# Expert stage of a routed decoder layer: normalising a tile one slot after its statistics instead of two, and scattering it back one slot later instead of two

## The chip, the cores and the metric

The kernel runs on one core of one Trainium2 chip. The metric is the device time of one execution in microseconds (us). A core has a matrix engine (TensorE, PE in the profile), VectorE (DVE), ScalarE (ACT), GpSimd (POOL) and SyncE (SP). They run side by side and meet only through semaphores.

## The reference, cut to what matters

```python
x = _layernorm(x + parameter_attention(x))
x = _layernorm(x + cross_attention(x, ctx_768))
logits = x @ Wr + br                      # 8 experts
idx = argmax(logits); gate = softmax(logits)[idx]
out = 0
for ei in range(8):
    h = gelu(x @ W1[ei] + b1[ei])         # 128 -> 512
    y = h @ W2[ei] + b2[ei]               # 512 -> 128
    out = out + y * (gate * (idx == ei))
x = _layernorm(x + out)                   # (x - mean) / sqrt(var + eps), over 128 columns
```

There are 2048 tokens of 128 float32 values. Each token goes to one expert of eight.

## The kernel before

The first two stages (attention over parameter tokens, then cross-attention in 16 tiles of 128 tokens) end with a routing step: GpSimd scatters each token's row, with its gate and its token number, into a region of DRAM that belongs to its expert (L500). The change doesn't touch them.

The expert stage works on `TILES = 16 + 7 = 23` tiles of 128 rows, each of one expert. Every engine has its own stream of 23 slots, six of them (`U = 6`) to a round. `tiles(engine, slot)` writes out slots 0 to 5, runs slots 6 to 17 as two turns of a hardware loop with six slots in its body, and writes out slots 18 to 22. Instructions of one engine are issued in the written order, and a wait holds back everything that stands behind it on that engine. For tile t:

- SyncE loads 128 rows into `xs[t % 6]`, once VectorE has copied the token numbers out of that buffer (`token_ok`, L412).
- TensorE transposes the rows (L882), multiplies by W1 (L889, eight instructions) and by W2 (L898, eight instructions). It works up to two tiles ahead: `project` waits for `yb_ok` of tile t-2, which frees the PSUM bank.
- ScalarE copies the transposed rows and applies the gelu (L1067, L1074).
- VectorE adds the bias ("bias", L1421), computes gate * y + x ("residual", L1429), copies the token numbers out ("token", L1433), takes `bn_stats` ("stats", L1437), `bn_aggr` ("aggregate", L1403), adds eps ("eps", L1407), and normalises ("norm", L1411). It also copies the 644 columns of weights of the tile four ahead ("weights copy", L1399). An expert's number is read ahead of each such copy (L1394).
- GpSimd raises variance + eps to the power -1/2 ("power", L539), and scatters the tile's 128 rows to the output by their token numbers ("scatter", L530, an indirect DMA).

Between them the last steps of a tile form a chain over two engines: eps (VectorE) -> power (GpSimd) -> norm (VectorE) -> scatter (GpSimd). Buffers `r3`, `mv3`, `ve3`, `rs3` have three copies, `ot` (what is scattered) six.

In slot t VectorE's order before is: bias(t), aggregate(t-1), weights copy(t+4), eps(t-1), residual(t), token(t), norm(t-2), stats(t). GpSimd's order in its slot t is: scatter(t-2), power(t). SyncE ends the kernel when all scatters have landed (L419).

Of the kernel before, what the change touches and what calls it, by code (L numbers as in the profile page):

```python
# [19 lines left out]
def build_program(nc, x, ctx, key, value, wq, wk, wv, wo, bo, w1, b1, w2, b2, wr, br, out):  # L20
# [5 lines left out]
    H = INNER // DH  # L26
    HP = H // 2
    E, _, F = w1.shape
    T = B * L
    NT = T // P  # L30
# [5 lines left out]
    U = 6  # L36
    TILES = NT + E - 1
    ROUNDS = -(-TILES // U)
    LAST = TILES - U * (ROUNDS - 1)
# [15 lines left out]
    with es:  # L55
# [220 lines left out]
        def wait(eng, s, n):  # L276

            if not isinstance(n, int) or n > 0:
                eng.wait_ge(s, n)

        def waits_apart(eng, *waits):


            counts = [n if isinstance(n, int) else eng.to_reg(n) for _, n in waits]
            eng.wait_ge(const_ok, 1)
            for (s, _), n in zip(waits, counts):
                wait(eng, s, n)

        def tiles(eng, slot):

            for u in range(U):
                slot(0, u)
            with eng.Fori(1, ROUNDS - 1) as i:
                for u in range(U):
                    slot(i, u)
            for u in range(LAST):
                slot(ROUNDS - 1, u)
# [49 lines left out]
        def ahead(i, u, n):  # L347

            if isinstance(i, int) and U * i + u + n >= TILES:
                return None  # L350
            return i + (u + n) // U, (u + n) % U

        def back(i, u, n):

            return (i, u - n) if u >= n else (i - 1, u - n + U)
# [67 lines left out]
        def _(pl):  # L423
# [80 lines left out]
            def slot(p, s, last=False):  # L504
                if not (isinstance(p, int) and p == 0):
                    scatter(p - 1, s - 1)
                x1t_copy(p + 2, s)
                rstd(p)
# [4 lines left out]
            for s in range(4):  # L513
                slot(s, s)
            with pl.Fori(1, NT // 4 - 1) as i:
                for s in range(4):
                    slot(4 * i + s, s)
            slot(NT - 4, 0, last=True)
            slot(NT - 3, 1, last=True)
            rstd(NT - 2)  # L520
# [6 lines left out]
            def scatter_out(i, u):  # L527

                waits_apart(pl, (o3_ok, U * i + u + 1))
                g.indirect_dma_start(out=of,  # L530
                                     out_offset=bass.IndirectOffsetOnAxis(ap=token[:, u, :].bitcast(U32), axis=0),
                                     in_=ot[:, u, :], in_offset=None, bounds_check=last_token,
                                     oob_is_err=False).then_inc(out_ok[u], 16)

            def slot(i, u):
                if not (isinstance(i, int) and U * i + u < 2):
                    scatter_out(*back(i, u, 2))
                pl.wait_ge(ve3_ok, U * i + u + 1)
                g.tensor_tensor(rs3[:, u % 3, :], ve3[:, u % 3, :], minus_half[:, 0:1], ALU.pow).then_inc(rs3_ok, 1)  # L539

            tiles(pl, slot)
            scatter_out(ROUNDS - 1, LAST - 2)
            scatter_out(ROUNDS - 1, LAST - 1)


# [546 lines left out]
        def _(dve):  # L1092
# [86 lines left out]
            def split_ctx(n, slot):  # L1179
                dve.wait_ge(ctxt_ok, n + 1)  # L1180
                if not (isinstance(n, int) and n < 2):
                    dve.wait_ge(kz_ps, OPEN + 8 * (2 * n - 5) + 7)
                v.tensor_copy(ctxt_hi[:, slot, :], ctxt[:, slot, :]).then_inc(ctxt_hi_ok, 1)
                dve.wait_ge(ctxt_hi_ok, n + 1)
                v.tensor_tensor(ctxt_lo[:, slot, :], ctxt[:, slot, :], ctxt_hi[:, slot, :].bitcast(F32), ALU.subtract
                                ).then_inc(ctxt_lo_ok, 1)
# [93 lines left out]
            def slot(p, s, n, last=False):  # L1280
                first = isinstance(p, int) and p == 0

                def z_at(which):

                    mine = [(at, g) for at, g in places(s, last) if shared(g)]
                    if mine:
                        at, g = mine[which]
                        z_part(OPEN + 8 * p + at, kz_of(at), (s // 2 + g[0]) % 2, g)

                maxes(p + 1)  # L1290
                if not first:
                    read_ranks(p - 1)
                subtract_max(p + 1)
                if isinstance(p, int) and p == PADDED:
                    dve.wait_ge(count_ps, 1)
                    v.tensor_tensor(pad_at[:, :], rank_bank[0:1, :], region_base[0:1, :], ALU.add
                                    ).then_inc(pad_at_ok, 1)
                z_at(0)
                if not first:
                    finish_row(p - 1, (s - 1) % 2)  # L1300
                sums(p + 1)
                add_x1(p)
                reciprocals(p + 1)
                stats2(p)
                if s % 2 == 1:
                    z_at(1)
                norm2(p, s)
                normalise(p + 1)
                if s % 2 == 0:
                    z_at(1)  # L1310
                if s % 2 == 0 and not last:
                    split_ctx(n + 2, (s // 2) % 2)
                if last and s == 1:
                    maxes(NT - 1)
                    subtract_max(NT - 1)
                choose(p)
# [76 lines left out]
            def expert_load(i, u):  # L1393
                return dve.value_load(expert_of[0:1, bass.ds(U * i + u, 1)], min_val=0, max_val=E - 1)  # L1394

            def expert_copy(i, u, e):

                wait(dve, h_ok, FC * (U * i + u - U + 1))
                v.tensor_copy(ew[:, u, :], ew_all[:, bass.ds(e, 1), :]).then_inc(ew_ok, 1)  # L1399

            def scales3(i, u):
                waits_apart(dve, (st3_ok, U * i + u + 1))
                v.bn_aggr(mv3[:, u % 3, :], st3[:, u % 3, :]).then_inc(mv3_ok, 1)  # L1403

            def add_eps3(i, u):
                dve.wait_ge(mv3_ok, U * i + u + 1)
                v.tensor_tensor(ve3[:, u % 3, :], mv3[:, u % 3, 1:2], eps[:, 0:1], ALU.add).then_inc(ve3_ok, 1)  # L1407

            def norm3(i, u):
                dve.wait_ge(rs3_ok, U * i + u + 1)  # L1410
                v.tensor_scalar(ot[:, u, :], r3[:, u % 3, :], mv3[:, u % 3, 0:1], rs3[:, u % 3, :],  # L1411
                                ALU.subtract, ALU.mult).then_inc(o3_ok, 1)

            def slot(i, u):

                t, b = U * i + u, u % 2
                after = ahead(i, u, 4)
                if after:
                    e = expert_load(*after)
                dve.wait_ge(y_ps, t + 1)  # L1420
                v.tensor_tensor(yb[:, b, :], bank[4 + b][:, 0:D], ew[:, u, F + FC:EW], ALU.add).then_inc(yb_ok, 1)  # L1421
                if not (isinstance(i, int) and t < 1):
                    scales3(*back(i, u, 1))
                if after:
                    expert_copy(*after, e)
                if not (isinstance(i, int) and t < 1):
                    add_eps3(*back(i, u, 1))
                dve.wait_ge(yb_ok, t + 1)
                v.scalar_tensor_tensor(r3[:, u % 3, :], yb[:, b, :], xs[:, u, GATE:GATE + 1], xs[:, u, 0:D],  # L1429
                                       ALU.mult, ALU.add).then_inc(r3_ok, 1)  # L1430
                if not (isinstance(i, int) and i == 0):
                    dve.wait_ge(out_ok[u], 16 * i)
                v.tensor_copy(token[:, u, :], xs[:, u, TOKEN:TOKEN + 1]).then_inc(token_ok, 1)  # L1433
                if not (isinstance(i, int) and t < 2):
                    norm3(*back(i, u, 2))
                dve.wait_ge(r3_ok, t + 1)
                v.bn_stats(st3[:, u % 3, :], r3[:, u % 3, :]).then_inc(st3_ok, 1)  # L1437

            for u in range(4):
                expert_copy(0, u, expert_load(0, u))  # L1440
            tiles(dve, slot)
            scales3(ROUNDS - 1, LAST - 1)
            add_eps3(ROUNDS - 1, LAST - 1)
            norm3(ROUNDS - 1, LAST - 2)
            norm3(ROUNDS - 1, LAST - 1)


# [21 lines left out]
```

## Time and profile before

| | |
|---|---|
| median of 3 runs | 307.21 us (307.14 to 307.68) |
| profiled execution | 307.45 us, of which its span (first to last instruction) 305.6 us |
| mean granted TensorE clock | 0.977 |
| busy share of the span | PE 92%, DVE 73%, ACT 70%, POOL 29% |
| expert stage | from about 247.9 us (first rows landed) to the end |
| first and last scatter start | 257.78 us, 301.12 us |

Shares over the whole span say little here, as the long cross-attention stage dominates them. The expert stage has to be read by itself. "Busy" leaves out waits, register instructions and the time in which an engine's sequencer prepares an instruction; the chain of waits calls such time "issue", or by the sequencer's name (DVEq, POOLq).

### The profile page before, as it was taken

How to read it: one execution, taken by the hardware profiler on the slowest of the kernel's cores; microseconds unless marked ns; L12 is line 12 of the kernel's file. 1: busy time of each engine (PE TensorE's matmuls, PEld its weight loads, DVE VectorE, ACT ScalarE, POOL GpSimd, SP SyncE). 2: the span in 40 equal slices, each digit the busy share in tenths (PEclk: the TensorE clock that was granted, in tenths of full speed). 3: DMA queues.
4: the chain of work that ended last, by engine and by line, in shares of the span. 5: the costliest groups of instructions: out<-in, count | busy, mean ns of one | idle time of the engine just before them, and what ended most of it. 6: DMA issues, size and time to landing. Idle time of an engine off the chain costs nothing.

```text
span 305.6 us, 7257 instructions
## 1 busy us (share of the span) xinstructions
PE 282.4 (92%) x2203; PEld 225.7 (74%) x2206; DVE 223.4 (73%) x740; ACT 214.5 (70%) x536; POOL 88.3 (29%) x148
## 2 busy tenths in 40 slices
PE   8899999999999999999999999999787699999950
PEld 3699998768679679679668678678554369999940
DVE  2367767466978978978968978978995637887870
ACT  2966378699986987978968978978745246666620
POOL 3014462000022022022022022112203204887884
PEclk9999999999999999999999999999999599999995
DMA  7999201000000000000000000000171021222110
GB/s 211 238 357 292 73 0 28 0 0 2 13 12 10 16 9 21 6 9 22 3 9 9 0 9 9 0 11 10 47 225 32 20 54 34 67 55 55 45 35 7
DMA packets 20172, 15.69 MB, mean 51 GB/s; under 512 B 4029, under 2 KB 17247, under 8 KB 20144
## 3 DMA queue, kind: packets, MB, share of 16 engines
q1 hardware_dynamic: 18896, 13.20, 15.7%
q0 software_dynamic: 1248, 2.14, 2.2%
q8 instruction: 15, 0.25, 0.3%
q14 instruction: 13, 0.11, 0.1%
HBM read 10.56 MB, written 5.22 MB: 52 GB/s over the span
## 4 chain that ended last, share of the span: by engine, by line
PE 67%; DVE 11%; issue 7%; POOL 6%; ACT 3%; DMA 1%; DVEq 1%; POOLq 1%; SPq 0%
PE b L738 9%; PE b L773 9%; PE b L689 6%; PE b L697 5%; PE b L690 5%; PE b L691 4%; PE b L699 4%; PE b L698 4%; PE b L750 4%; PE b L602 4%; POOL out L530 2%; PE b L889 2%; PE b L898 2%; POOL kp_all L539 1%; PE b L552 1%
## 5 line engine op out<-in xcount | busy, mean ns | idle before, releaser
L345 ACT ACTIVATE z_all<-b 64x256 f32<-64x256 f32 x192 | 72.5, 377 | 6.7 <-PE b L699 3.4
L500 POOL DMA_INDIRECT routed_rows<-row,posi x16 | 16.8, 1048 | 119.7 <-DVE posi L1278 119.3
L995 ACT ACTIVATE kp_all<-b 128x512 f32<-128x512 f32 x64 | 38.2, 597 | 18.5 <-PE b L691 16.5
L689 PE MATMUL b<-ctxt_hi,a_hi 96*128 96x256 f32 x128 | 39.8, 311 | 0.0
L690 PE MATMUL b<-ctxt_lo,a_hi 96*128 96x256 f32 x128 | 36.2, 282 | 0.0
L691 PE MATMUL b<-ctxt_hi,a_lo 96*128 96x256 f32 x128 | 36.0, 281 | 0.0
L1074 ACT ACTIVATE kp_all<-b,kp_all 128x128 f32<-128x128 f32 x92 | 26.3, 369 | 13.7 <-PE b L889 13.7
L345 DVE COPY z_all<-b 64x256 f32<-64x256 f32 x64 | 26.5, 414 | 9.3 <-PE b L699 8.5
L738 PE MATMUL b<-kp_all,x1t 128*64 128x512 f32 x128 | 31.0, 605 | 1.8 <-POOL x1t L486 1.5
L773 PE MATMUL b<-z_all,pt_sb 128*64 128x128 f32 x512 | 31.5, 276 | 0.6 <-ACT pt_sb L1016 0.3
L773 PEld LDWEIGHTS b<-z_all,pt_sb 128*64 128x64 f32 x512 | 27.7, 137 | 4.9 <-issue 2.6
L689 PEld LDWEIGHTS b<-ctxt_hi,a_hi 96*128 96x128 f32 x128 | 24.2, 189 | 8.8 <-ACT kp_all L995 6.4
L697 PE MATMUL b<-b_hi,ctxt_hi 96*128 96x512 f32 x64 | 27.6, 430 | 0.4 <-ACT z_all L345 0.4
L530 POOL DMA_INDIRECT out<-kp_all x23 | 24.1, 1048 | 7.4 <-issue 7.4
L699 PE MATMUL b<-b_hi,ctxt_lo 96*128 96x512 f32 x64 | 25.4, 397 | 0.0
L698 PE MATMUL b<-split,ctxt_hi 96*128 96x512 f32 x64 | 25.2, 394 | 0.0
L898 PE MATMUL b<-w_all,kp_all 128*128 x184 | 24.5, 276 | 0.6 <-DVE kp_all L1421 0.4
L889 PE MATMUL b<-kp_all 128*128 128x128 f32 x184 | 24.8, 278 | 0.0
L690 PEld LDWEIGHTS b<-ctxt_lo,a_hi 96*128 96x128 f32 x128 | 24.1, 189 | 0.7
L1208 DVE TENSOR_REDUCE smax<-b 128x16 f32<-128x1024 f32 x16 | 19.6, 1222 | 6.5 <-PE b L738 6.5
L691 PEld LDWEIGHTS b<-ctxt_hi,a_lo 96*128 96x128 f32 x128 | 24.1, 188 | 0.0
L898 PEld LDWEIGHTS b<-w_all,kp_all 128*128 128x128 f32 x184 | 22.4, 192 | 0.9 <-issue 0.9
(155 smaller groups left out, 594.8 us busy)
## 6 DMA issues: line engine op xcount, KB each, us to landing
routed_rows<-pad_row SPq DMA_DIRECT2D x8, 264.0 KB, 3.2
ew_all<-in_L_ffn_W SPq DMA_DIRECT2D x1, 2048.0 KB, 13.2
kp_all<-routed_rows SPq DMA_DIRECT2D x23, 66.0 KB, 1.9
x_in<-in_x SPq DMA_DIRECT2D x4, 256.0 KB, 4.6
ctx_in<-in_ctx SPq DMA_DIRECT2D x8, 96.0 KB, 2.0
z_all<-in_L_xattn_Wq SPq DMA_DIRECT2D x1, 512.0 KB, 5.2
z_all<-in_L_xattn_Wo SPq DMA_DIRECT2D x1, 512.0 KB, 8.6
ew_all<-in_L_ffn_b SPq DMA_DIRECT2D x1, 512.0 KB, 14.5
```

Source lines behind the costliest of these rows:

```text
L345: return copy(z_all[L * h2:L * (h2 + 1), q, pair, b, 2 * four:2 * four + 2, :], src, *how)
L689: mm(half, ah, ctxt_hi[:, q, :], start=True, stop=False)
L690: mm(half, ah, ctxt_lo[:, q, :], start=False, stop=False)
L691: m = mm(half, al, ctxt_hi[:, q, :], start=False, stop=True)
L697: mm(o, hi, bh, start=True, stop=False)
L698: mm(o, hi, bl, start=False, stop=False)
L699: m = mm(o, lo, bh, start=False, stop=True)
L738: m = mm(bank[half][L * b:L * (b + 1), :].rearrange("q (h k) -> q h k", k=L), x1t[:, s % 2, L * b:L * (b + 1)], kp_all[:, q, 8 * half:8 * ...
L773: m = mm(o[L * b:L * (b + 1), :], pt_sb[:, c, L * b:L * (b + 1)], z_all[:, q, j, b, c, :], start=(c == 0), stop=(c == HP - 1))
L889: m = mm(bank[2 + u % 2][:, P * c:P * (c + 1)], ew[:, u, P * c:P * (c + 1)], xst[:, u % 2, :], start=True, stop=True)
L898: m = mm(bank[4 + u % 2][:, 0:D], ht[:, u % 2, c, :], w2_all[:, bass.ds(e, 1), c, :], start=(c == 0), stop=(c == FC - 1))
L995: m = a(kp_all[:, q, 2 * g[2]:2 * g[2] + 2, :], bank.rearrange("p (c t) -> p c t", t=256), ACT.Copy)
```

## The change

VectorE's slot t becomes: bias(t), norm(t-1), residual(t), token(t), stats(t), weights copy(t+4), aggregate(t), eps(t). So all statistics of a tile are taken in its own slot, and it is normalised in the next. GpSimd's slot t becomes: scatter(t-1), power(t). After the last slot VectorE has one norm left and GpSimd one scatter. Nothing is added to or left out of the computation; the number of instructions of each kind stays.

```diff
             def slot(i, u):
-                if not (isinstance(i, int) and U * i + u < 2):
-                    scatter_out(*back(i, u, 2))
+                if not (isinstance(i, int) and U * i + u < 1):
+                    scatter_out(*back(i, u, 1))
                 pl.wait_ge(ve3_ok, U * i + u + 1)
                 g.tensor_tensor(rs3[:, u % 3, :], ve3[:, u % 3, :], minus_half[:, 0:1], ALU.pow).then_inc(rs3_ok, 1)
 
             tiles(pl, slot)
-            scatter_out(ROUNDS - 1, LAST - 2)
             scatter_out(ROUNDS - 1, LAST - 1)
...
                 v.tensor_tensor(yb[:, b, :], bank[4 + b][:, 0:D], ew[:, u, F + FC:EW], ALU.add).then_inc(yb_ok, 1)
                 if not (isinstance(i, int) and t < 1):
-                    scales3(*back(i, u, 1))
-                if after:
-                    expert_copy(*after, e)
-                if not (isinstance(i, int) and t < 1):
-                    add_eps3(*back(i, u, 1))
+                    norm3(*back(i, u, 1))
                 dve.wait_ge(yb_ok, t + 1)
                 v.scalar_tensor_tensor(r3[:, u % 3, :], yb[:, b, :], xs[:, u, GATE:GATE + 1], xs[:, u, 0:D],
                                        ALU.mult, ALU.add).then_inc(r3_ok, 1)
                 if not (isinstance(i, int) and i == 0):
                     dve.wait_ge(out_ok[u], 16 * i)
                 v.tensor_copy(token[:, u, :], xs[:, u, TOKEN:TOKEN + 1]).then_inc(token_ok, 1)
-                if not (isinstance(i, int) and t < 2):
-                    norm3(*back(i, u, 2))
                 dve.wait_ge(r3_ok, t + 1)
                 v.bn_stats(st3[:, u % 3, :], r3[:, u % 3, :]).then_inc(st3_ok, 1)
+                if after:
+                    expert_copy(*after, e)
+                scales3(i, u)
+                add_eps3(i, u)
...
             tiles(dve, slot)
-            scales3(ROUNDS - 1, LAST - 1)
-            add_eps3(ROUNDS - 1, LAST - 1)
-            norm3(ROUNDS - 1, LAST - 2)
             norm3(ROUNDS - 1, LAST - 1)
```

## Rows read from the trace of the kernel before

**Rows 1.** Busy time by stretch: start:end, length, engines' busy us, granted clock.

```profile
235.00:240.00 5.00, 1.71 (x9) 1.15 (x9) 3.21 (x24) 1.02 (x6) 1.77 (x3) 0.68 0.02 3
...
262.00:290.00 28.00, 27.73 (x242) 27.20 (x242) 23.10 (x111) 18.64 (x70) 22.38 (x28) 1.00 0.21 55
```

**Rows 2.** Chain that ended last, expert stage: start us, length us, what.

```profile
255.54 0.11 PE b L882
...
257.43 0.11 PE b L882
...
278.60 0.70 POOL out L530
```

**Rows 3.** Timeline of GpSimd, expert stage: start us, duration us, instruction.

```profile
254.59 0.60 POOL L539 TENSOR_TENSOR kp_all<-kp_all,minus_half 128x1 f32<-128x1 f32 x1 [11.91 <-DVE kp_all L1407]
...
257.78 1.35 POOL L530 DMA_INDIRECT out<-kp_all  x1 [0.71 <-issue]
...
259.92 1.10 POOL L530 DMA_INDIRECT out<-kp_all  x1 [0.18 <-issue]
...
280.59 1.03 POOL L530 DMA_INDIRECT out<-kp_all  x1 [0.36 <-issue]
281.65 0.61 POOL L539 TENSOR_TENSOR kp_all<-kp_all,minus_half 128x1 f32<-128x1 f32 x1
282.62 1.02 POOL L530 DMA_INDIRECT out<-kp_all  x1 [0.36 <-issue]
```

**Rows 4.** Timeline of VectorE: one copy in slot 4, then slot 14 and the next bias.

```profile
259.66 0.47 DVE L1399 COPY kp_all<-ew_all 128x644 f32 x1
...
280.36 0.29 DVE L1421 TENSOR_TENSOR kp_all<-b,kp_all 128x128 f32<-128x128 f32 x1 [0.35 <-issue]
...
280.69 0.50 DVE L1399 COPY kp_all<-ew_all 128x644 f32 x1
...
281.17 0.34 DVE L1429 SCALAR_TENSOR_TENSOR kp_all<-kp_all 128x128 f32<-128x128 f32 x1
...
281.49 0.34 DVE L1411 TENSOR_SCALAR kp_all<-kp_all 128x128 f32<-128x128 f32 x1
281.75 0.28 DVE L1437 BATCH_NORM_STATS2 kp_all<-kp_all 128x6 f32<-128x128 f32 x1
282.29 0.29 DVE L1421 TENSOR_TENSOR kp_all<-b,kp_all 128x128 f32<-128x128 f32 x1 [0.26 <-issue]
```

**Rows 5.** Timeline of VectorE: the first tiles.

```profile
251.60 0.29 DVE L1421 TENSOR_TENSOR kp_all<-b,kp_all 128x128 f32<-128x128 f32 x1 [3.71 <-PE b L898]
...
252.58 0.29 DVE L1437 BATCH_NORM_STATS2 kp_all<-kp_all 128x6 f32<-128x128 f32 x1
253.68 0.29 DVE L1421 TENSOR_TENSOR kp_all<-b,kp_all 128x128 f32<-128x128 f32 x1 [0.80 <-PE b L898]
...
256.65 0.34 DVE L1411 TENSOR_SCALAR kp_all<-kp_all 128x128 f32<-128x128 f32 x1
```

**Rows 6.** Timeline of all engines: the last tiles.

```profile
296.20 0.29 DVE L1437 BATCH_NORM_STATS2 kp_all<-kp_all 128x6 f32<-128x128 f32 x1
296.59 0.18 DVE L1403 BATCH_NORM_AGGREGATE kp_all<-kp_all 128x2 f32<-128x6 f32 x1
296.81 0.16 DVE L1407 TENSOR_TENSOR kp_all<-kp_all,eps 128x1 f32<-128x1 f32 x1
297.21 0.58 POOL L539 TENSOR_TENSOR kp_all<-kp_all,minus_half 128x1 f32<-128x1 f32 x1
297.83 0.41 DVE L1411 TENSOR_SCALAR kp_all<-kp_all 128x128 f32<-128x128 f32 x1 [0.86 <-POOL kp_all L539]
...
301.12 0.97 POOL L530 DMA_INDIRECT out<-kp_all  x1 [0.30 <-issue]
```

**Rows 7.** Timelines of VectorE and GpSimd: the last routing scatter and its release.

```profile
240.74 0.15 DVE L1278 CAST posi<-posf 128x1 int32<-128x1 f32 x1
...
241.70 0.97 POOL L500 DMA_INDIRECT routed_rows<-row,posi  x1 [2.20 <-DVE posi L1278]
```

## The prediction

> **What bounds the kernel now.** I first took the busy time by stretch, because shares over the whole span hide the expert stage. From 262 to 290 us TensorE is busy 27.73 of 28.00 us, VectorE 23.10 and GpSimd 22.38 [rows 1]: three engines close to one another, and a small wait on any of them can become the bound. The chain of waits says which of them it is. Early in the stage it runs along TensorE at 257.43 - 255.54 = 1.89 us a tile; it then passes to VectorE, and from the scatter at 278.60 it stays on GpSimd and its hand-offs nearly to the end [rows 2]. So I need GpSimd's and VectorE's timelines, and in them not only the durations but the gaps.
>
> In the loop, one GpSimd slot is power (0.61 us), a gap of 0.36, scatter (1.02) [rows 3]. That gap is no fixed cost. Norm(12) ends at 281.49 + 0.34 = 281.83 [rows 4], and its scatter starts at 282.62 [rows 3]: 0.79 us later. I compared scatters 4 to 16 with their norms in the same way, and all lie at 0.79 or 0.80. Scatter 0 too: norm(0) ends at 256.65 + 0.34 = 256.99 [rows 5], scatter at 257.78 [rows 3], 0.79. Where the norm was over long before, only 0.18 us stands between the power and the scatter (scatter 1) [rows 3]. So **a scatter that has to wait for VectorE starts 0.79 us after it is released**, a "lead" that the column of busy time doesn't hold. That this isn't due to the power still running in that time is seen in another place: the last routing scatter, with GpSimd idle for 2.20 us, starts at 241.70 where its release ends at 240.74 + 0.15 = 240.89, so 0.81 us later [rows 7].
>
> Today that lead costs little, since the power of the tile after next runs in it. The power of tile t waits on nothing that scatter(t-2) started, and norm(t-2) waits on a power that was over two slots ago.
>
> **The change, part by part.** No instruction is added or removed, so nothing is priced by count; only order changes. What it changes is who waits for whom. GpSimd's new order is scatter(t-1), power(t), scatter(t), and norm(t), which needs power(t), must be over before scatter(t). Between power(t) and scatter(t) nothing is left on GpSimd to do. The four steps now form a ring, once round for each tile:
>
> - scatter(t-1): 1.02 to 1.10 us [rows 3]
> - end of the scatter to the power behind it: 281.65 - (280.59 + 1.03) = 0.03 [rows 3]
> - power(t): 0.59 (0.58 to 0.61) [rows 3, 6]
> - end of the power to the norm that waits for it: 297.83 - 297.79 = 0.04 in these rows [rows 6], 0.03 or 0.04 in the other pairs; I take 0.03
> - norm(t): 0.41 in the row where it waited for the power [rows 6], 0.34 where it did not [rows 4]; the five that waited have a mean of 0.39, which I take
> - end of the norm to scatter(t): the lead, 0.79 [rows 3, 4]
>
> For the scatter I choose between two rows. VectorE's weights copy now stands behind stats. Counted from the start of norm(t-1), the residual starts about 0.33 later, stats 0.37 after that (the residual's 0.34 and a hand-off), the copy one VectorE step of 0.26 later (norm to stats, 281.49 to 281.75 [rows 4]): 0.96. The scatter starts at 0.39 + 0.79 = 1.18. The copy is then 0.22 us ahead of the scatter and overlaps its start. In the trace, scatter 1 at 259.92 has a copy 0.26 us ahead (259.66 [rows 4]) and takes 1.10 [rows 3]; the loop's scatters begin together with or before their copy and take 1.02 or 1.03. I take 1.10 with a copy (scatters 1 to 17), 1.03 without (18 to 21). So one round is 1.10 + 0.03 + 0.59 + 0.03 + 0.39 + 0.79 = 2.93 us with a copy and 2.86 without, against about 1.97 now.
>
> The Trainium skill, page "SBUF — State Buffer", section "SBUF: two separate sides", says that a float32 SBUF-to-SBUF copy on VectorE locks GpSimd out of their shared ports, so that GpSimd can't write the descriptors of its DMA until the copy is over. The rows show 0.07 us for such an overlap; by the page's rule a scatter would be held to the end of the copy, which is the first rival below.
>
> **Does VectorE keep up inside the ring?** Stats(t) end at about 0.70 + 0.29 = 0.99 after the norm's start. Aggregate and eps take from the end of stats at 296.49 to 296.97, 0.48 us [rows 6]; the copy adds at most its 0.50 [rows 4]. So eps(t) is there by 1.97, and GpSimd is free for power(t) at 0.39 + 0.79 + 1.10 + 0.03 = 2.31. The next bias starts some 0.5 us after the last instruction's start (281.75 to 282.29, with the reading of the expert's number in between [rows 4]), near 2.3, and ends before norm(t) at 2.93. VectorE has about 0.3 us to spare; the moved copy, aggregate and eps are hidden beneath GpSimd. TensorE with 1.89 us a tile also waits. It waits through `yb_ok`, and its output is needed only after 2.93, so this costs nothing. The row loads on SyncE's queue follow the token copies, six tiles ahead at the slower pace. Token(t) waits for scatter(t-6), five rounds back.
>
> **The start is earlier.** Slot 0 has the same five instructions up to stats, which end at 252.58 + 0.29 = 252.87 [rows 5], only with the copy last. Aggregate and eps follow with 0.48: 253.35. Before, they stood behind bias(1), so that the first power started at 254.59 [rows 3]. Now it starts at about 253.43 and ends at 254.03. Bias(1) ends at 253.68 + 0.29 = 253.97 [rows 5], in time. Norm(0) ends at 254.06 + 0.39 = 254.45, and scatter 0 starts at 254.45 + 0.79 = 255.24, instead of 257.78: a gain of 2.54 us. It is all that the change can win, as nothing else on the chain gets shorter.
>
> **The sum.** Scatter 0 is the first of its kind and took 1.35 [rows 3]; its round is 2.93 + 0.25 = 3.18. Then 17 rounds of 2.93 = 49.81 and 4 of 2.86 = 11.44. Scatter 22 starts at 255.24 + 3.18 + 49.81 + 11.44 = 319.67 instead of 301.12 [rows 6]. What follows it (its own 0.97 us, the landing, SyncE's end) stays. So the time is 18.55 us longer: 307.45 + 18.55 = 326.0 for an execution like the profiled one. That one lay 0.24 above the median of the runs, which gives **325.8 us**.
>
> Bounds of the terms: scatter 1.02 throughout (-1.7), norm 0.34 (-1.1); upward, lead 0.82 (+0.7), power 0.61 (+0.4), and a turn of the loop that VectorE's spare 0.3 us doesn't hide (the bias at slot 12 came some 0.5 us late, of which 0.2 would show, three times: +0.6). The own range of this case is 323.0 to 327.5.
>
> **Rivals.**
> 1. The weights copy holds the scatter back until it is over. Copy from 0.96 to 1.46 against a scatter due at 1.18: 0.28 us more a round, but 0.07 are in the 1.10 already. 17 x 0.21 = 3.6, so 329.4 us. For it: the copy falls just there in every round. Against: 1.10 and not more in the rows with that overlap. Chance 0.08.
> 2. The lead is spent while GpSimd waits, since it now idles 0.42 us before the release, which it didn't in the loop. With 0.36 instead of 0.79 a round is 2.50 with a copy: 22 x 0.43 = 9.5 less, 316.3 us. Against: 0.81 in rows 7, after an idle of 2.20. Chance 0.08.
> 3. Other side: the lead and the norm don't lengthen the round at all, because GpSimd works on over them and stays bound by its own work (scatter 1.03, power 0.59, gaps 0.03 and 0.18, with 0.1 for the copy: 1.93 to 1.97 a tile). Then the earlier start remains, and the time is 307.21 - 2.54 = 304.7 us. It needs a round below (301.12 - 255.24) / 22 = 2.09 us; my sum has 2.86 at least. As power(t) stands before scatter(t) in the queue and norm(t) between them in the data, I see nothing that can run in that gap. Chance 0.04.
> 4. TensorE, now busy 1.89 of 2.93 us (65%), is granted its lower clock. From 235 to 240 us it was busy for 1.71 of 5.00 us, and the mean grant was 0.68 [rows 1], so for part of that stretch it had 1.2 GHz and not 2.4. At 1.2 GHz a tile would take 3.78 us, more than the ring. In all rounds: 22 x 0.85 = 18.7 more, 344 us; in a few, 327 to 330. Against: a TensorE slowed that far is busy all the time, and from 262 to 290, busy throughout, it was granted 1.00. Chance 0.05, mostly for the smaller size. The page "TensorE: Matmul & The Clock Gate" of the Trainium skill, Part 1, says it so: the default is the throttled state, and activity releases it.
>
> **How the numbers follow.** The serial ring has 0.75, the rivals 0.08, 0.08, 0.04 and 0.05. The range of 8 in 10 reaches out to the first rival and the small form of the fourth above, and part of the way to the second below: 320 to 330. About 0.2% (0.6 us) is what a measurement of this kernel can tell from no change. Faster by more than that: only the third rival, 0.03 of its 0.04. Within it: the round would have to fall close to 2.09, the other 0.01. Slower: all the rest, 0.96.
>
> **What the changed kernel's profile would show.** On GpSimd, each power followed by an idle gap of about 1.2 us (0.03 + 0.39 + 0.79), then the scatter; a power 2.9 us after the last. On VectorE, every norm waiting for the power, and only 0.03 us behind its end. The distance from the end of a norm to its scatter stays at 0.79; this is the number on which most hangs. Scatters at 1.10 with the copy 0.2 ahead. The first scatter at 255.2. TensorE idle for about a third of the time, at granted clock 1.00. The prediction is wrong if the gap behind the power is shorter than 1.2 (second rival), if scatters come at the end of the copies (first), if bias or eps end later than power and scatter allow (VectorE's spare time misjudged), or if the granted clock falls.

## The result and the profile after

The changed kernel takes 325.33 us (median of 4 runs, 325.13 to 325.65); the kernel before takes 307.44 us (307.14 to 308.23) in the same comparison. The ratio is 1.058, with a 95% interval of 1.056 to 1.060: slower by 17.9 us. The forecast was 325.8 us.

The busy time by stretch of the kernel after (start:end, length, busy us of PE, weight loads, DVE, ACT and POOL with their instructions, granted clock, DMA) shows what every engine lost:

```profile
244.00:245.00 1.00, 1.00 (x4) 0.30 (x2) 0.00 (x0) 0.00 (x0) 0.00 (x0) 0.50 0.00 0
...
262.00:290.00 28.00, 24.21 (x170) 20.20 (x169) 18.13 (x77) 13.96 (x51) 16.22 (x20) 1.00 0.16 42
...
308.00:314.00 6.00, 1.15 (x8) 0.97 (x8) 3.12 (x15) 0.00 (x0) 3.59 (x5) 0.69 0.06 19
```

The first of these stretches lies ahead of the expert stage and counts only for the start, below. The kernel before has there:

```profile
244.00:245.00 1.00, 1.00 (x6) 0.47 (x5) 0.00 (x0) 0.00 (x0) 0.00 (x0) 1.00 0.00 0
```

Against the same stretch of 28 us before [rows 1], GpSimd ran 20 instructions instead of 28 and TensorE 170 matmuls instead of 242, with the clock at 1.00 in both. From 308 to 314 us the clock averages 0.69, but TensorE's last eight matmuls are its only ones there, and from 308 to 310, where they ran, it was 1.00: none of its work was held up. Everything goes at 0.7 of the pace and no engine is full: a chain across engines sets the time. The timeline of GpSimd names it (start, duration, instruction, idle time before it and its releaser):

```profile
253.83 0.57 POOL L539 TENSOR_TENSOR kp_all<-kp_all,minus_half 128x1 f32<-128x1 f32 x1 [11.15 <-DVE kp_all L1406]
255.58 1.09 POOL L530 DMA_INDIRECT out<-kp_all  x1 [1.18 <-DVE kp_all L1410]
...
281.56 1.12 POOL L530 DMA_INDIRECT out<-kp_all  x1 [1.17 <-DVE kp_all L1410]
282.71 0.58 POOL L539 TENSOR_TENSOR kp_all<-kp_all,minus_half 128x1 f32<-128x1 f32 x1
284.46 1.12 POOL L530 DMA_INDIRECT out<-kp_all  x1 [1.18 <-DVE kp_all L1410]
...
304.80 1.09 POOL L530 DMA_INDIRECT out<-kp_all  x1 [1.17 <-DVE kp_all L1410]
...
307.68 1.03 POOL L530 DMA_INDIRECT out<-kp_all  x1 [1.17 <-DVE kp_all L1410]
...
318.93 1.03 POOL L530 DMA_INDIRECT out<-kp_all  x1 [1.17 <-DVE kp_all L1410]
```

The power still follows the scatter at once, but behind each power GpSimd now idles for 1.17 to 1.20 us, where [rows 3] show 0.18 and 0.36 once the scatters follow one another. A round in the loop is 284.46 - 281.56 = 2.90 us. Scatter 0 starts at 255.58, 17 at 304.80, 18 at 307.68 and 22 at 318.93.

The chain that ended last (start, length, what) shows one such round piece by piece:

```profile
282.71 0.59 POOL kp_all L539
283.30 0.03 issue
283.32 0.36 DVE kp_all L1410
283.68 0.02 issue
283.71 0.02 POOLq L279
283.73 0.50 issue
284.23 0.03 POOLq L538
284.26 0.20 issue
284.46 0.58 POOL out L530
```

Power, norm, then 0.79 us in which nothing of the ring runs (283.67 to 284.46; VectorE goes on with the next tile's residual, stats and copy meanwhile), then the scatter, its row here cut short at a loop boundary. On VectorE (timeline) the norm waits for the power in all but one round of the loop. The exception, at a turn of the loop, shows how close VectorE is:

```profile
283.32 0.35 DVE L1410 TENSOR_SCALAR kp_all<-kp_all 128x128 f32<-128x128 f32 x1 [0.31 <-POOL kp_all L539]
...
284.81 0.16 DVE L1406 TENSOR_TENSOR kp_all<-kp_all,eps 128x1 f32<-128x1 f32 x1
286.05 0.29 DVE L1420 TENSOR_TENSOR kp_all<-b,kp_all 128x128 f32<-128x128 f32 x1 [1.09 <-issue]
286.26 0.34 DVE L1410 TENSOR_SCALAR kp_all<-kp_all 128x128 f32<-128x128 f32 x1
```

The bias there comes 1.09 us after the last instruction, where it is 0.58 to 0.79 in the other slots of the loop. The power had ended at 285.62 + 0.58 = 286.20, and without the delay norm would have begun at 286.23. It cost 0.03 us.

### The profile page after: what moved, and what is told of

Read it like the earlier page. It is cut to its first block, busy times and chain, and to the rows that moved or that the text cites. A ratio compares the mean times of both kernels' runs of the same rounds, so it can differ in the third digit from the quotient of the medians.

```text
span 323.4 us, 7253 instructions
## 1 busy us (share of the span) xinstructions
PE 291.3 (90%) x2203; PEld 228.0 (70%) x2206; DVE 227.3 (70%) x740; ACT 215.9 (67%) x536; POOL 89.1 (28%) x148
## 4 chain that ended last, share of the span: by engine, by line
PE 62%; POOL 13%; DVE 10%; issue 9%; ACT 3%; POOLq 1%; DVEq 0%
PE b L737 9%; PE b L772 8%; POOL out L530 7%; PE b L688 5%; PE b L696 4%; PE b L689 4%; PE b L690 4%; PE b L698 4%; POOL kp_all L539 4%; PE b L697 4%; PE b L749 4%; PE b L551 4%; PE b L601 3%; DVE kp_all L1410 3%; PE b L583 1%
## 5 line engine op out<-in xcount | busy, mean ns | idle before, releaser
L530 POOL DMA_INDIRECT out<-kp_all x23 | 25.1, 1091 | 27.0 <-DVE kp_all L1410 27.0
L897 PE MATMUL b<-w_all,kp_all 128*128 x184 | 25.7, 282 | 4.9 <-DVE kp_all L1420 3.4
L888 PE MATMUL b<-kp_all 128*128 128x128 f32 x184 | 25.8, 284 | 1.3 <-DVE kp_all L1398 0.8
L888 PEld LDWEIGHTS b<-kp_all 128*128 128x128 f32 x184 | 22.3, 191 | 3.5 <-DVE kp_all L1398 3.0
```

The source lines that it names most:

```text
L530: g.indirect_dma_start(out=of, out_offset=bass.IndirectOffsetOnAxis(ap=token[:, u, :].bitcast(U32), axis=0), in_=ot[:, u, :], in_offset=No ...
L888: m = mm(bank[2 + u % 2][:, P * c:P * (c + 1)], ew[:, u, P * c:P * (c + 1)], xst[:, u % 2, :], start=True, stop=True)
L897: m = mm(bank[4 + u % 2][:, 0:D], ht[:, u % 2, c, :], w2_all[:, bass.ds(e, 1), c, :], start=(c == 0), stop=(c == FC - 1))
```

## The experiments

**The two halves of the change, each alone.** If the ring scatter, power, norm, lead is the cause, GpSimd's half alone must bring it, with VectorE untouched.

VectorE's new order with GpSimd's old one:

```diff
-                if not (isinstance(i, int) and U * i + u < 1):
-                    scatter_out(*back(i, u, 1))
+                if not (isinstance(i, int) and U * i + u < 2):
+                    scatter_out(*back(i, u, 2))
```

> Half of the change: VectorE's new order, GpSimd's old one (scatter(t-2), power(t)). Theory: the scatter waits for a norm that was over one round before, so it starts 0.18 us behind the power, and the round is the same 2.32 us as with the power first (power, norm, and VectorE's statistics in series): 312.5 us (311 to 314), the gap ahead of each scatter 0.18 and not 1.17. Rival A (VectorE's order sets the pace): within 1 us of 325.3. Rival B (no loss without the new place of the scatter): 307.

Measured: 315.90 us, ratio to before 1.026 (1.025 to 1.028). That is above the expected band and near neither rival. So VectorE's new order costs 8.2 us even with GpSimd's old one; what sets the round there is read below, in the kernel with the power first, which takes the same time.

GpSimd's new order with VectorE's old one (the kernel before with this edit, and the last `scatter_out(ROUNDS - 1, LAST - 2)` left out):

```diff
-                if not (isinstance(i, int) and U * i + u < 2):
-                    scatter_out(*back(i, u, 2))
+                if not (isinstance(i, int) and U * i + u < 1):
+                    scatter_out(*back(i, u, 1))
```

> The other half alone: VectorE's old order (norm(t-2) in slot t), GpSimd's new one (scatter(t-1), power(t)). Theory: the ring scatter(t-1) -> power(t) -> norm(t) -> lead -> scatter(t) doesn't depend on the slot in which VectorE normalises, so the round is again 2.8 to 2.9 us; the first scatter is as late as in the kernel before (257.8), so 257.8 + 22 x 2.87 = 320.9 for the last, 327.4 us (326 to 329). Rival A (VectorE's new order sets the pace): near 307, since VectorE is unchanged.

Measured: 328.54 us, ratio 1.068 (1.066 to 1.069), inside the band that was expected. With VectorE's order untouched the kernel is 3 us slower than with the whole change. So the loss does not need VectorE's new order, and rival A falls. In GpSimd's timeline all the gaps behind the powers that follow the first scatter are 1.17 or 1.18 us.

**Power first, then scatter(t-1).** This takes the scatter and its lead out of the ring and leaves the rest of the change:

```diff
             def slot(i, u):
-                if not (isinstance(i, int) and U * i + u < 1):
-                    scatter_out(*back(i, u, 1))
                 pl.wait_ge(ve3_ok, U * i + u + 1)
                 g.tensor_tensor(rs3[:, u % 3, :], ve3[:, u % 3, :], minus_half[:, 0:1], ALU.pow).then_inc(rs3_ok, 1)
+                if not (isinstance(i, int) and U * i + u < 1):
+                    scatter_out(*back(i, u, 1))
```

> The changed kernel with one edit on GpSimd: in its slot t it does power(t) first and scatter(t-1) behind it. VectorE is left as changed. Theory (a ring scatter, power, norm, lead on GpSimd's order): the scatter and its 0.79 us lead leave the ring. What is left is power(t) -> norm(t) -> residual, token, stats, copy, aggregate, eps(t+1) -> power(t+1): 0.58 + 0.03 + 1.62 (norm start to eps end, with the copy) + 0.09 = 2.32 us a tile, 2.12 without the copy; 18 and 4 rounds of these instead of 2.90 and 2.81, and 0.3 us more at the end for two scatters behind the last power: 312.5 us (311 to 314). Rival A (VectorE's new order sets the pace, as stats, aggregate and eps of one tile now wait for each other in one slot): within 1 us of 325.3. Rival B (all of the loss comes from the scatter's place): 307 or less.

Measured: 315.66 us, ratio 1.026 (1.024 to 1.028). Of the 17.9 us, 9.7 go with the scatter's place. The figure itself missed by 3 us, and so did that of VectorE's half. The timeline of VectorE in this kernel says why:

```profile
290.91 0.16 DVE L1406 TENSOR_TENSOR kp_all<-kp_all,eps 128x1 f32<-128x1 f32 x1
291.66 0.29 DVE L1420 TENSOR_TENSOR kp_all<-b,kp_all 128x128 f32<-128x128 f32 x1 [0.60 <-issue]
291.87 0.34 DVE L1410 TENSOR_SCALAR kp_all<-kp_all 128x128 f32<-128x128 f32 x1
```

Norm follows bias after 0.21 us and waits for nobody; the power of its tile (291.16, 0.57 us) was over at 291.73. What sets the round of 2.46 us (2.46 to 2.54 inside the loop, more at its turns) is VectorE itself, with 0.75 us from the start of eps to the start of bias. Before, 0.54 us lay between stats and the next bias [rows 4]. I took the gap for the read of the expert's number, which stood ahead of bias in both orders, and moved it.

**The read hidden.** The kernel with the power first, and:

```diff
                 after = ahead(i, u, 4)
-                if after:
-                    e = expert_load(*after)
                 dve.wait_ge(y_ps, t + 1)
...
                 v.tensor_copy(token[:, u, :], xs[:, u, TOKEN:TOKEN + 1]).then_inc(token_ok, 1)
+                if after:
+                    e = expert_load(*after)
                 dve.wait_ge(r3_ok, t + 1)
```

> The kernel with the power first (315.66 us) and one more edit on VectorE: the expert's number for the weights copy is read between norm and stats, where VectorE has the residual, token and norm running, and not ahead of bias, behind eps. In that kernel VectorE no longer waited for the power in tiles 1 to 17, and 0.58 to 0.69 us lay idle ahead of each bias. Theory: that idle time is the read, which the new order puts behind eps, the last link of a chain; hidden, VectorE's own slot falls below 2.3 and the ring of power, norm, statistics and eps sets the round at 2.32 us (2.12 in the last four): 18 x (2.51 - 2.32) = 3.3 us less, 312.3 us (311.5 to 313.2), with VectorE's norm waiting for the power again. Rival (the idle time is the hand-off from TensorE): 315.7.

Measured: 316.16 us, ratio 1.028 (1.026 to 1.030), so nothing is gained. (The edit puts the read behind token, as in the new order norm stands ahead of the residual; the expectation's "between norm and stats" is true of it, but less work covers it.) The timeline of VectorE:

```profile
278.56 0.16 DVE L1406 TENSOR_TENSOR kp_all<-kp_all,eps 128x1 f32<-128x1 f32 x1
278.65 0.29 DVE L1418 TENSOR_TENSOR kp_all<-b,kp_all 128x128 f32<-128x128 f32 x1
279.41 0.35 DVE L1410 TENSOR_SCALAR kp_all<-kp_all 128x128 f32<-128x128 f32 x1 [0.46 <-POOL kp_all L537]
...
280.15 0.29 DVE L1430 BATCH_NORM_STATS2 kp_all<-kp_all 128x6 f32<-128x128 f32 x1
280.38 0.58 DVE L1398 COPY kp_all<-ew_all 128x644 f32 x1
...
281.08 0.16 DVE L1406 TENSOR_TENSOR kp_all<-kp_all,eps 128x1 f32<-128x1 f32 x1
```

The cause was named rightly: bias now follows eps by 0.09, and norm waits for the power again. But the ring I had put at 2.32 us is 2.52. From the start of norm to the end of eps it takes 281.24 - 279.41 = 1.83 us, where the changed kernel's loop has 284.97 - 283.32 = 1.65 (the 1.62 of the expectation holds ahead of the loop). Stats start 0.09 later after norm than in the changed kernel, behind the read, and the copy takes 0.58, not 0.50. A cost was moved out of VectorE's slot into the ring of the power.

**A shorter step in the ring.** The changed kernel with the power's operation replaced:

```diff
-                g.tensor_tensor(rs3[:, u % 3, :], ve3[:, u % 3, :], minus_half[:, 0:1], ALU.pow).then_inc(rs3_ok, 1)
+                g.tensor_tensor(rs3[:, u % 3, :], ve3[:, u % 3, :], minus_half[:, 0:1], ALU.add).then_inc(rs3_ok, 1)
```

> The changed kernel, with an addition in place of the power in GpSimd's instruction of the ring. This changes what is computed (the scale of each row is wrong); its time is of use only as a price. The addition took 0.18 to 0.20 us in the routing stage, the power takes 0.58. Theory (the four steps are in series): each of 22 rounds gets 0.40 shorter, 8.8 us in all: 316.5 us; up to 1 more, as the round (2.50) then meets VectorE's own slot of about 2.5. Rival (something else than the series sets the round, such as loads of rows or TensorE): 323 or more.

Measured: 316.49 us, ratio 1.029 (1.027 to 1.031), 8.8 us less than the changed kernel. The instruction took 0.20 us, and 0.38 x 22 = 8.4. The agreement in the total is partly luck: in the profiled execution the first scatter came 0.76 us earlier (254.82), and the 22 rounds took 54.90 instead of 63.35 us. In the loop norm often waits for bias rather than for the addition, and VectorE's own slot lengthens some rounds there, up to 2.92 us. The clean reading is behind the loop (timelines of VectorE and GpSimd), where norm waits for the addition for 0.77 us:

```profile
303.83 0.35 DVE L1410 TENSOR_SCALAR kp_all<-kp_all 128x128 f32<-128x128 f32 x1 [0.77 <-POOL kp_all L539]
```

```profile
302.58 0.99 POOL L530 DMA_INDIRECT out<-kp_all  x1 [1.16 <-DVE kp_all L1410]
303.59 0.20 POOL L539 TENSOR_TENSOR kp_all<-kp_all,minus_half 128x1 f32<-128x1 f32 x1
304.96 0.99 POOL L530 DMA_INDIRECT out<-kp_all  x1 [1.17 <-DVE kp_all L1410]
```

The round is 2.38 us there instead of 2.81: 0.38 of the 0.43 are the shorter instruction, and 0.04 the scatter at 0.99 instead of 1.03. What is taken out of the GpSimd instruction comes out of the round: the steps are in series.

**Whose is the lead?** The indirect scatter replaced by a plain DMA from the same queue:

```diff
-                g.indirect_dma_start(out=of,
-                                     out_offset=bass.IndirectOffsetOnAxis(ap=token[:, u, :].bitcast(U32), axis=0),
-                                     in_=ot[:, u, :], in_offset=None, bounds_check=last_token,
-                                     oob_is_err=False).then_inc(out_ok[u], 16)
+                g.dma_start(by_tile[bass.ds(P * (U * i + u), P), :], ot[:, u, :]).then_inc(out_ok[u], 16)
```

> The changed kernel, with each indirect scatter replaced by a plain DMA from GpSimd's queue that writes the tile to a scratch tensor in the order of the tiles. It leaves the scatter to the output's rows out. It tells whether the 0.79 us lead between the release and the start belongs to the indirect form. Theory A (the lead is the preparation of the indirect form on GpSimd's sequencer): the gap from the end of norm to the start of the DMA falls to 0.3 us or less. Theory B (every DMA that GpSimd issues has it): 0.7 to 0.8. In both the round changes by the sum of the lead's and the instruction's differences, 22 times; with the same instruction time of 1.03, A gives 325.3 - 22 x 0.45 = about 315 (then near VectorE's own pace), B 325.

Measured: 313.98 us, ratio 1.021 (1.019 to 1.023). From the timelines of VectorE and GpSimd:

```profile
277.15 0.34 DVE L1409 TENSOR_SCALAR kp_all<-kp_all 128x128 f32<-128x128 f32 x1
...
278.00 0.50 DVE L1397 COPY kp_all<-ew_all 128x644 f32 x1
...
278.20 0.58 POOL L532 DMA_DIRECT2D by_tile<-kp_all  x1 [1.21 <-DVE kp_all L1409]
...
301.99 0.35 DVE L1409 TENSOR_SCALAR kp_all<-kp_all 128x128 f32<-128x128 f32 x1 [0.50 <-POOL kp_all L538]
...
302.89 0.58 POOL L532 DMA_DIRECT2D by_tile<-kp_all  x1 [0.94 <-DVE kp_all L1409]
```

In the loop norm ends at 277.49 and the DMA starts 0.71 us later, as theory B has it. In the slots that are written out the lead is shorter: 302.89 - 302.34 = 0.55, and 0.55 to 0.61 in all of them, which neither theory gives. The indirect scatter has 0.78 to 0.80 inside and outside the loop. So most of the lead, but not all of it, comes with a plain DMA as well; that the extra 0.15 us in the loop is the address taken from the loop's counter is not shown. The indirect form costs more in the instruction, 1.03 against 0.58 us. The time itself fitted neither figure, as this instruction is shorter and the round of the ring (about 2.3) falls below VectorE's own 2.4 to 2.5 us.

**Copy and scatter.** Two kernels shift the weights copy against the scatter of the changed kernel. Behind eps:

```diff
-                if after:
-                    expert_copy(*after, e)
                 scales3(i, u)
                 add_eps3(i, u)
+                if after:
+                    expert_copy(*after, e)
```

> The changed kernel with the weights copy moved behind eps, so that it starts about 0.2 us after the scatter instead of 0.2 us before it. Theory: a scatter that starts inside a copy takes 1.09 to 1.12 us, one whose copy comes later 1.03, so 18 scatters get 0.08 shorter: 1.4 us less, 323.9 us (323.3 to 324.5). Rival (the copy holds GpSimd up wherever the two overlap, as copy and scatter still do): scatters stay at 1.1, 325.3. Rival (the copy now makes the next bias late and VectorE's spare 0.3 to 0.5 us is used up): 326 or more.

Measured: 323.80 us, ratio 1.053 (1.052 to 1.055). And ahead of stats:

```diff
+                if after:
+                    expert_copy(*after, e)
                 dve.wait_ge(r3_ok, t + 1)
                 v.bn_stats(st3[:, u % 3, :], r3[:, u % 3, :]).then_inc(st3_ok, 1)
-                if after:
-                    expert_copy(*after, e)
```

> The changed kernel with the weights copy moved ahead of stats, 0.25 us earlier: it then runs from 0.64 to 1.13 us after the start of norm, and is over as the scatter starts at 1.14. Theory from four kernels so far (a scatter is held to about 0.14 us before the end of a copy that runs when it starts: 0.30 longer with 0.44 us of copy left, 0.09 longer with 0.23 left, nothing with a copy that starts just behind it): scatters take 1.03, the round 2.81, and the time equals that of the kernel with the copy behind eps, 323.8 us. Rival (the copy hurts in the lead too): 325.3 or more.

Measured: 324.26 us, ratio 1.053 (1.052 to 1.055). Both come out as expected, 1.1 to 1.5 us below the changed kernel's median. From the first scatter to the last the traces have 62.01 and 62.04 us, against 63.35 in the changed kernel. In each the scatters in the loop take 1.02 or 1.03 us, bar one of 1.13 in the first. The kernel with VectorE's old order, in which the copy isn't tied to the ring, shows the whole effect. Its timelines of VectorE and GpSimd, two tiles in a row:

```profile
278.38 0.50 DVE L1398 COPY kp_all<-ew_all 128x644 f32 x1
...
281.58 0.52 DVE L1398 COPY kp_all<-ew_all 128x644 f32 x1
```

```profile
278.45 1.33 POOL L530 DMA_INDIRECT out<-kp_all  x1 [1.17 <-DVE kp_all L1410]
...
281.56 1.03 POOL L530 DMA_INDIRECT out<-kp_all  x1 [1.17 <-DVE kp_all L1410]
```

A copy 0.07 us ahead of the scatter makes it 0.30 longer; one 0.02 us behind it, nothing. With 0.23 us of the copy left at the scatter's start (the changed kernel) it is 0.09 longer. So a scatter that starts within a copy grows by what is left of the copy, less about 0.14 us. This can't be put as a scatter that needs something the copy holds from 0.14 us after its start on, as a copy that begins 0.02 us behind the scatter would then hold it too. It matters which of the two begins first; why isn't shown, and neither is why the one scatter of 1.13 us is longer, whose copy began 0.52 us behind it. The plain DMA above, with 0.30 us of the copy left at its start, takes 0.58 us as it does without a copy.

**A version of the kernel before that is faster.** The experiments found 0.3 us of every slot in the kernel before that VectorE spends on the read of the expert's number. Moved between norm and stats, with the copy behind stats:

```diff
-                if after:
-                    e = expert_load(*after)
                 dve.wait_ge(y_ps, t + 1)
...
-                if after:
-                    expert_copy(*after, e)
...
                     norm3(*back(i, u, 2))
+                if after:
+                    e = expert_load(*after)
                 dve.wait_ge(r3_ok, t + 1)
                 v.bn_stats(st3[:, u % 3, :], r3[:, u % 3, :]).then_inc(st3_ok, 1)
+                if after:
+                    expert_copy(*after, e)
```

> The kernel before the change (not the changed one), with the read of the expert's number moved between norm and stats, and the weights copy behind stats. Theory: in the loop VectorE's slot is about 1.97 us, of which 0.26 to 0.36 ahead of bias is that read; hidden, VectorE needs about 1.75, TensorE's 1.89 sets the pace, and GpSimd (1.83 of work a tile) is not left behind: 1.5 to 3 us less than before, 304.5 to 306. Rival (the start of the scatter, held by a copy that now runs ahead of it, takes the gain back): 307 to 309.

Measured: 306.41 us, ratio 0.9955 (0.9935 to 0.9976), a small gain, and between the two expected bands. Its timelines of GpSimd and VectorE show something that may have taken the rest:

```profile
285.19 0.89 POOL L539 TENSOR_TENSOR kp_all<-kp_all,minus_half 128x1 f32<-128x1 f32 x1
```

```profile
285.54 0.50 DVE L1399 COPY kp_all<-ew_all 128x644 f32 x1
```

The power, 0.58 us otherwise, ends at 286.08, 0.04 behind the copy's end at 286.04. So I placed the copy beneath the scatter, by reading the number one slot ahead:

```diff
                                        ALU.mult, ALU.add).then_inc(r3_ok, 1)
+                if after:
+                    expert_copy(*after, read[0])
...
                     norm3(*back(i, u, 2))
+                if u < U - 1 and ahead(i, u, 5):
+                    read[0] = expert_load(*ahead(i, u, 5))
                 dve.wait_ge(r3_ok, t + 1)
```

> The kernel before the change, with the expert's number for the next slot read between norm and stats (in the first slot of six it is read ahead of bias, as before), and the weights copy behind the residual. In the kernel with the read hidden and the copy behind stats (306.41 us), each copy ran beneath GpSimd's power, which ended 0.04 us behind the copy, after 0.66 to 1.05 us instead of 0.58. Theory: behind the residual the copy starts about 0.1 us after the scatter, where it holds up nothing; GpSimd's work is 1.83 to 1.85 us a tile, TensorE's 1.89 sets the pace: 1 to 1.5 us less, 305.0 to 305.5. Rival (VectorE's slot grows back, as the later norm releases the scatter later): 306.4 to 307.5.

Measured: 306.85 us, ratio 0.9972 (0.9961 to 0.9983). Faster than before too, but no better than the last; the rival's band held it. All but one of the powers in the loop are back at 0.58 or 0.59 us, as meant (timeline of GpSimd):

```profile
280.32 1.03 POOL L530 DMA_INDIRECT out<-kp_all  x1 [0.36 <-issue]
281.38 0.58 POOL L539 TENSOR_TENSOR kp_all<-kp_all,minus_half 128x1 f32<-128x1 f32 x1
282.18 1.03 POOL L530 DMA_INDIRECT out<-kp_all  x1 [0.22 <-issue]
```

but norm now stands behind the copy, and its lead shows again ahead of some scatters (0.36). So the longer powers were not what kept the gain small, or the gain was handed from one wait to another; the two kernels don't tell which.

## Why the prediction was right, point by point

- **The ring.** Right, and shown by three edits: it comes with GpSimd's half alone (328.54), goes with the power first (315.66), and its round shrinks by what one of its steps shrinks (2.81 to 2.38 us behind the loop).
- **The terms of the round.** Forecast 1.10 + 0.03 + 0.59 + 0.03 + 0.39 + 0.79 = 2.93; read from the trace 1.12 + 0.03 + 0.58 + 0.03 + 0.35 + 0.79 = 2.90. The waited norm took 0.34 or 0.35 and not the mean of 0.39. In the last four rounds (318.93 - 307.68) / 4 = 2.81 against 2.86. All 22 rounds: 63.35 us against 64.43.
- **The lead** was the number on which most hung, read from gaps of a kernel in which it was nearly hidden: 0.79 in both traces. Rival 2, that it would be spent in the wait, did not happen.
- **The start.** Forecast 255.24, measured 255.58. The first bias came at 252.06 instead of 251.60 [rows 5], 0.46 us that the sum had no term for. It isn't the change's doing: ahead of the first tile TensorE runs matmuls on a filler buffer (L551), and while they ran, back to back, its granted clock rose later than in the kernel before (0.50, that is 1.2 GHz, from 244 to 245, against 1.00 before, in the rows of the result). They took longer, and the first tile's transpose began at 247.68 instead of 247.02. In the kernel with the addition, whose order on both engines is the changed one, the clock was at 1.00 in that stretch and the first bias came at 251.32. Why it comes later in some executions isn't shown. The extra 0.25 us for a first scatter did not come (1.09). It had nothing to do with being first: in the kernel with VectorE's old order, scatters in the middle of the loop took 1.33 us behind a copy just ahead of them, and in the kernel before a copy had begun 0.01 us ahead of the first scatter (at that distance a scatter may also go free, as 1.03 us at 271.86 shows).
- **The copy on the scatter.** Forecast 0.07 us more, measured 0.09 in the loop and 0.06 ahead of it. Rival 1 (held to the end of the copy) is true in kind and was too dear by my price: the copy ended 0.23 us after the scatter's start, and 0.14 of that cost nothing. Of the Trainium skill's page "SBUF — State Buffer", section "SBUF: two separate sides": by its rule, that GpSimd can't write descriptors while VectorE's copy holds the ports, a copy just ahead of the scatter would hold it for nearly all of its 0.5 us. The trace agrees within that 0.14 for the indirect scatter: 1.33 us instead of 1.03, and a power that ends 0.04 us behind the copy. The plain DMA, at 0.58 us with and without a copy, doesn't follow it.
- **VectorE's spare time.** Forecast about 0.3 us; norm's waits in the loop were 0.18 to 0.39, and none at slot 12. The turn of the loop I feared at 0.2, three times, cost 0.03 once (slot 12). What I did not draw from it: with 0.3 us to spare in a ring of 2.93, VectorE's own slot had grown from at most 1.97 to about 2.6 us (2.46 measured). It stood right under the ring, and decided three experiments (power first, VectorE's half, plain DMA).
- **TensorE.** The clock stayed at 1.00 through the loop, as forecast. The sign I named, idle for a third of the time, was wrong as a reading of the profile, which shows 24.21 of 28.00 us busy. A group of eight matmuls by itself is shown as 1.15 us (308.00 to 314.00 above), where eight take 8 x 27.73 / 242 = 0.92 in the full stream [rows 1]. The count fell by 30% (170 against 242), and that is what should be read.
- **The sum.** Scatter 22 at 318.93 against 319.67. The 0.74 us are -1.08 of the rounds and +0.34 of the start, and the span 323.4 follows.

- **The other rivals.** TensorE wasn't slowed, and the round didn't stay near GpSimd's own 1.97 us.

As a whole the change loses 22 rounds of 2.88 - 1.97 = 0.91 us, 20.0 us, and wins 257.78 - 255.58 = 2.2 us at the start; together 17.8.

## What to carry to other kernels

When one engine serves a chain at two points, its order between them decides whether consecutive tiles overlap. Follow one tile round the new order, add what it passes through, and compare that with the busiest engine's time a tile; a distance of one slot less is harmless only while the ring stays below it. Measure the time from a release to the start in the old trace, even where other work covers it: 0.79 us that cost little became a quarter of the round. And look for the bound right beneath the one you remove: in the two kernels at 315.7 and 315.9 us it took a quarter of the gain that was expected.

## What the runs showed that I had not expected

In this kernel a DMA that GpSimd issues, and for which it has to wait, starts 0.55 to 0.8 us after it is released: 0.79 if it is indirect, 0.71 if it is plain and in the loop, 0.56 if it is plain and written out. An idle time of 1.2 or of 2.2 us [rows 7] makes hardly a difference to the indirect one (0.79, 0.81). The instruction's own time differs more: 1.03 against 0.58 us.

GpSimd and VectorE's copy of 644 float32 columns get in each other's way by phase, not by amount: with the same work on both, one scatter took from 1.02 to 1.35 us, and one power from 0.58 to 1.05.

The two halves of the change cost 20.8 and 8.2 us alone and 17.9 together. Bounds that replace one another don't add up.
